# Back transform's set-up moved into the ring of graph products, second layer norm's moments taken tile by tile

### What does this kernel compute?

```python
# x: (16, 512, 128), adj: (512, 512)
x = _layernorm(x + lstm_windows(x, adj))
x = _layernorm(x + diffusion(x, adj))    # 8 steps: h + dt * (alph/2 * (adj @ h - h) + h @ w_eff - h + x0)
# third block:
deg = sum(A, 0) + sum(A, 1) - diag(A)
_, U = eigh(normalised laplacian of A)
agg = U.T @ x
out = relu(agg @ W1 + b1) @ W2 + b2
x = _layernorm(x + U @ out)
x = _layernorm(x + edge_attention(x))
```

### What was edited?

The set-up of `back_transform` becomes steps of `ORDER`, spread among the last eight diffusion steps (`q` = 3, `g` = 1 and 0): the taus as columns, the Gram products, the flip, eleven `raise` steps (squarings), six `join` steps (the growing inverse; each adds the old inverse by a product with the identity) and four `refl_t` steps. There are eleven slots for eight diffusion steps, so the last three slots stand behind the last diffusion step. ScalarE evicts these steps; GpSimd makes the mask, masks the Gram products and adds the identity to the first inverse. The moments of the second layer norm are taken by ScalarE right behind each eviction of a `g` = 0 step, four tiles at a time. `back_transform` begins with the transposes of the eigenvectors and goes straight on to the four blocks. Buffers that are dead by then are used again.

```diff
--- before.py
+++ after.py
@@ -957,6 +957,9 @@
         half = before_cube[:, 1152:1664]
         scaled, keep, part_of_M = (before_cube[:, 1664 + i * D:1664 + (i + 1) * D] for i in range(3))
         dcol = sb("dcol", [P, 1])
+        upper = size2[:].rearrange("p i w l -> p (i w l)")[:, 0:P].bitcast(F32)
+        pw = k.adj[:].rearrange("p c n -> p (c n)").rearrange("p (i t b m) -> p i t b m", i=2, t=2, m=P)
+        refl_t = k.u_t
         sq = k.vec[:, 0:2, :].rearrange("p c (n t) -> p (c n) t", t=2)
         rec = sb("rec", [P, 2, C])
         gam, mask = early, k.u
@@ -1002,6 +1005,8 @@
         tanh_ready = sem("tanh_ready")
         state_ready = sem("state_ready")
         bias_added = sem("gate_bias_added")
+        masked = sem("gram_masked")
+        inv_begun = sem("inv_begun")
         norm = Moments(nc, ctx, k, "0", home=spare[:, 2 * N:2 * N + 4 * C * B].rearrange("p (i t) -> p i t", i=4),
                        junk=state[:].rearrange("p i (t d) -> p (i t) d", d=D))
         block = ctx.enter_context(nc.Block())
@@ -1025,6 +1030,15 @@
                 ORDER += [(q, g, nt) for nt in range(C)]
                 if (q, g) == (0, 2):
                     ORDER.append(("bias", 0))
+        LEVELS = 7
+        SLOTS = [[("tau", 0), ("refl_t", 0)], [("gram", 0), ("refl_t", 1)], [("flip", 0), ("refl_t", 2)], [("refl_t", 3)]]
+        for j in range(1, LEVELS):
+            SLOTS.append([("raise", j, t) for t in range(1 if j == LEVELS - 1 else 0, 2)] + ([("join", j - 1)] if j > 1 else []))
+        SLOTS.append([("join", LEVELS - 1)])
+        tail = [step for step in ORDER if step[0] == B // 4 - 1 and step[1] < 2]
+        ORDER = ORDER[:len(ORDER) - len(tail)]
+        for n in range(max(len(SLOTS), len(tail))):
+            ORDER += (SLOTS[n] if n < len(SLOTS) else []) + ([tail[n]] if n < len(tail) else [])
         place = {step: n for n, step in enumerate(ORDER)}
         at = {}
         RATE = 5.0
@@ -1056,6 +1070,10 @@
                 return place["square", C - 1]
             if kind == "bias":
                 return place[("sum", 1) if i == 2 else ("bias", i + 1)]
+            if kind == "raise":
+                return place["raise", i - 1, 1] if i > 1 else place["flip", 0]
+            if kind == "join":
+                return max(place["raise", i, 1], place["join", i - 1] if i > 1 else -1)
             if kind in range(B // 4):
                 return max(place[other, kind * 4 + 3] for other in ("turn_x", "once", "twice"))
             return -1
@@ -1153,6 +1171,34 @@
                                 for c in range(C):
                                     last = pe.matmul(there, S3[:, c, nt * P:(nt + 1) * P], bias[:, (i + 1) % 2, c, :],
                                                      start=False, stop=(c == C - 1))
+                    elif kind == "tau":
+                        for b in range(C):
+                            last = pe.matmul(here[:, b:b + 1], k.tau[0:1, b * P:(b + 1) * P], k.ones[0:1, 0:1],
+                                             start=True, stop=True)
+                    elif kind == "gram":
+                        for b in range(C):
+                            for c in range(b, C):
+                                vb = k.refl[:, c, b * P:(b + 1) * P]
+                                last = pe.matmul(here[:, b * P:(b + 1) * P], vb, vb, start=(c == b), stop=(c == C - 1))
+                    elif kind == "flip":
+                        pe.wait_ge(masked, 1)
+                        for b in range(C):
+                            last = pe.transpose(here[:, b * P:(b + 1) * P], pw[:, 0, 1, b, :], k.ident[:])
+                    elif kind == "raise":
+                        old, t = (i - 1) % 2, step[2]
+                        for b in range(C):
+                            last = pe.matmul(here[:, b * P:(b + 1) * P], pw[:, old, 1 - t, b, :], pw[:, old, t, b, :],
+                                             start=True, stop=True)
+                    elif kind == "join":
+                        if i == 1:
+                            pe.wait_ge(inv_begun, 1)
+                        for b in range(C):
+                            there = here[:, b * P:(b + 1) * P]
+                            pe.matmul(there, pw[:, i % 2, 1, b, :], k.inv[:, b, :], start=True, stop=False)
+                            last = pe.matmul(there, k.ident[:], k.inv[:, b, :], start=False, stop=True)
+                    elif kind == "refl_t":
+                        for c in range(C):
+                            last = pe.transpose(here[:, c * P:(c + 1) * P], k.refl[:, c, i * P:(i + 1) * P], k.ident[:])
                     else:
                         q, g, nt = step
                         if (q, g, nt) == (0, 2, 0):
@@ -1287,10 +1333,33 @@
                         to, here = sums[:, i, :], here[0:1, :]
                     elif kind == "bias":
                         to = bias[:, i % 2, :, :].rearrange("p c d -> p (c d)")
+                    elif kind == "tau":
+                        act.activation(k.tau_col[:, 1, :], here[:, 0:C], ACT.Copy, scale=-1.0)
+                        to, here = k.tau_col[:, 0, :], here[:, 0:C]
+                    elif kind == "gram":
+                        act.wait_ge(free, place["tau", 0] + 1)
+                        for b in range(C):
+                            last = act.activation(pw[:, 0, 1, b, :], here[:, b * P:(b + 1) * P], ACT.Copy,
+                                                  scale=k.tau_col[:, 1, b:b + 1])
+                        last.then_inc(free, 1)
+                        yield
+                        continue
+                    elif kind in ("flip", "raise"):
+                        level, t = (0, 0) if kind == "flip" else (i % 2, step[2])
+                        if step == ("raise", 2, 0):
+                            act.wait_ge(inv_begun, 1)
+                        to = pw[:, level, t, :, :].rearrange("p b m -> p (b m)")
+                    elif kind == "join":
+                        to = k.tau[:]
+                    elif kind == "refl_t":
+                        to = refl_t[:, i, :]
                     else:
                         q, g, nt = step
                         to, here = held(q, g, nt), here.rearrange("p (b d) -> p b d", d=D)
                     act.copy(to, here).then_inc(free, 1)
+                    if kind in range(B // 4) and i == 0:
+                        act.wait_ge(free, n + 1)
+                        k.norm1.sums(act, [(nt, q * 4 + b) for b in range(4)])
                     if kind == "back" and i:
                         act.wait_ge(free, n)
                         norm.sums(act, by_batch[(i - 1) * C:i * C])
@@ -1369,6 +1438,14 @@
                     link(pool.tensor_scalar(part_of_M, power[:, n, :], dt * comb(n + i, i), None, ALU.mult))
                     link(pool.tensor_tensor(M[:, i, :], M[:, i, :], part_of_M, ALU.add))
             pool.nop().then_inc(M_ready, 1)
+            pool.wait_ge(free, place["gram", 0] + 1)
+            link(pool.affine_select(out=upper, in_=k.ones[:], compare_op=ALU.is_gt, fill=0.0, base=0,
+                                    pattern=[[1, P]], channel_multiplier=-1))
+            pool.tensor_tensor(pw[:, 0, 1, :, :], pw[:, 0, 1, :, :], upper.unsqueeze(1).broadcast_to([P, C, P]), ALU.mult)\
+                .then_inc(masked, 1)
+            pool.wait_ge(free, place["flip", 0] + 1)
+            pool.tensor_tensor(k.inv, pw[:, 0, 0, :, :], k.ident[:].unsqueeze(1).broadcast_to([P, C, P]), ALU.add)\
+                .then_inc(inv_begun, 1)
             pool.wait_ge(top_ready, 1)
             pool.partition_all_reduce(tops[:, 1:2], tops[:, 0:1], P, bass.bass_isa.ReduceOp.max).then_inc(tops_ready, 1)
 
@@ -1671,38 +1748,24 @@
 def back_transform(nc, k):
 
 
-    LEVELS = 7
     with ExitStack() as ctx:
         sb, ps, sem = allocators(nc, ctx)
-        tau_col = sb("tau_col", [P, C])
-        junk = sb("bjunk", [P, C, P])
-        upper = sb("upper", [P, P])
-        pw = sb("pw", [P, 2, C, P])
-        inv = sb("inv", [P, C, P])
-        refl_t = sb("refl_t", [P, C, N])
+        tau_col, inv, refl_t = k.tau_col[:, 0, :], k.inv, k.u_t
         scaled = sb("scaled", [P, N])
         solved = sb("solved", [P, N])
         area = ps("area", [P, 4, N])
         pe_done = sem("bt_pe_done")
         dve_done = sem("bt_dve_done")
-        consts = sem("bt_consts")
         dve_link = sem("bt_dve_link")
-        norm = Moments(nc, ctx, k, "1")
+        norm = k.norm1
         block = ctx.enter_context(nc.Block())
         ALL = [(c, b) for c in range(C) for b in range(B)]
 
         @block.scalar
         def _(act):
-            for first in range(0, C * B, 4):
-                norm.sums(act, ALL[first:first + 4])
             norm.act_root(act)
             norm.act_tiles(act, ALL)
 
-
-        @block.gpsimd
-        def _(pool):
-            pool.affine_select(out=upper[:], in_=k.ones[:], compare_op=ALU.is_gt, fill=0.0, base=0,
```

(68 more changed lines are left out.)

### What did one profiled run look like?

One profiled execution on the slowest core, in us unless ns is written; L12 is line 12 of the kernel. 1 busy time (PEld: TensorE's weight loads), 2 busy tenths in 40 slices (PEclk: granted clock), 3 DMA queues, 4 the chain that ended last, 5 costly groups with the idle time before them and its releaser, 6 DMA issues. The chain is left out here.

```text
span 4056.3 us, 69859 instructions
## 1 busy us (share of the span) xinstructions
PE 3395.3 (84%) x18245; PEld 2330.7 (57%) x18245; DVE 3229.0 (80%) x19438; ACT 1482.8 (37%) x5505; POOL 982.2 (24%) x3537
## 2 busy tenths in 40 slices
PE   3677878888888999999997589799778999779975
PEld 3665766666666777777776433443334666535633
DVE  6888988888888887787777799998899999723375
ACT  1333333333333333333333276454565111333305
POOL 2332332333333333332222265244500000000000
PEclk9955555555555555555555599799888999879967
DMA  3000000000000000000000000000000000000001
GB/s 84 2 2 2 2 2 2 1 2 1 1 2 1 1 1 1 1 1 1 1 1 1 1 1 1 1 1 1 1 1 1 1 1 1 1 0 1 1 0 42
DMA packets 14155, 17.13 MB, mean 4 GB/s; under 512 B 407, under 2 KB 10046, under 8 KB 13758
## 3 DMA queue, kind: packets, MB, share of 16 engines
q1 hardware_dynamic: 13758, 12.67, 1.1%
HBM read 8.47 MB, written 4.19 MB: 3 GB/s over the span
## 5 line engine op out<-in xcount | busy, mean ns | idle before, releaser
L579 POOL TENSOR_SCALAR x_scaled<-vwv,sc 128x4 f32<-128x4 f32 (+3 forms) x510 | 177.8, 349 | 1297.7 <-DVE y L455 858.0
L835 ACT ACTIVATE vwv<-v,sc 128x8 f32<-128x8 f32 (+3 forms) x510 | 153.5, 301 | 741.0 <-DVE sc L445 741.0
L1436 DVE SCALAR_TENSOR_TENSOR lanes<-lanes,rows,piv 128x60 f32<-128x60 f32 x1536 | 361.3, 281 | 6.0
L1444 DVE SCALAR_TENSOR_TENSOR piv<-piv,off,lanes 128x60 f32<-128x60 f32 x1536 | 357.3, 269 | 0.0
L737 PEld LDWEIGHTS totals<-pp_sum,ones 128*128 128x128 f32 x768 | 192.1, 311 | 277.9 <-DVE pp_sum L457 265.8
L685 PE MATMUL on_all<-x_on_pairs_sum,ones 128*128 128x4 f32 (+30 forms) x988 | 306.8, 404 | 49.5 <-ACT x_on_pairs_sum L848 23.8
L696 PEld LDWEIGHTS product<-x_parts,A_parts 128*128 128x128 f16 x7424 | 326.6, 115 | 36.9 <-DVE A_parts L389 24.1
L1090 PE MATMUL gate_ps<-h_sb,u 128*128 128x512 f32 (+1 forms) x504 | 317.2, 737 | 22.2 <-ACT gate L1260 22.2
L696 PE MATMUL product<-x_parts,A_parts 128*128 128x3 bf16 x7424 | 301.5, 168 | 24.2 <-DVE A_parts L389 23.1
L685 PEld LDWEIGHTS on_all<-x_on_pairs_sum,ones 128*128 128x128 f32 x988 | 247.8, 311 | 74.0 <-ACT x_on_pairs_sum L848 34.8
L737 PE MATMUL totals<-pp_sum,ones 128*128 128x2 f32 x768 | 223.8, 361 | 76.1 <-DVE pp_sum L457 71.3
(11 more groups left out here) (530 smaller groups left out, 8634.9 us busy)
## 6 DMA issues: line engine op xcount, KB each, us to landing
out_dram<-x_sb SPq DMA_DIRECT2D x4, 1024.0 KB, 7.0
adj_sb<-adj_dram SPq DMA_DIRECT2D x1, 1024.0 KB, 5.9
alpha<-L_gnn_alpha_train_dram SPq DMA_DIRECT2D x1, 256.0 KB
w<-L_gnn_Wg_dram SPq DMA_DIRECT2D x2, 64.0 KB
w<-L_gnn_W_dram SPq DMA_DIRECT2D x2, 64.0 KB
edge_row<-L_gnn_src_dram SPq DMA_DIRECT2D x1, 128.0 KB
edge_row<-L_gnn_dst_dram SPq DMA_DIRECT2D x1, 128.0 KB
x_sb<-x_dram SPq DMA_DIRECT2D x4, 0.5 KB, 10.5
```

The source lines that it names most:

```text
L579: link(pool.tensor_scalar(x_scaled[:, c0:C], x, tau, inv_nb, ALU.mult, ALU.mult))
L835: act.activation(vwv[:, c0:C, 2 + j, 0:3:2], v[:, c0:C].unsqueeze(2).broadcast_to([P, n, 2]), ACT.Copy, scale=tau).then_inc(vt_ready, 1)
L1436: pair(dve.scalar_tensor_tensor(out=term[:, way, :], in0=flat, scalar=rows[:, way, row:row + 1], in1=poly[:, b, way, s + 1, :], op0=ALU.su ...
L1444: pair(dve.scalar_tensor_tensor(out=poly[:, b, way, s + 2, :], in0=poly[:, b, way, s, :], scalar=off2[:, way, row:row + 1], in1=term[:, wa ...
```

### How long did it take before?

| | |
|---|---|
| time, median of 3 runs | 4053.24 us (4051.91 to 4054.67) |
| the profiled execution | 4058.05 us, its span 4056.3 us |
| TensorE matmul (PE) busy | 3395.3 us, 84% |
| VectorE (DVE) busy | 3229.0 us, 80% |
| ScalarE (ACT) busy | 1482.8 us, 37% |
| GpSimd (POOL) busy | 982.2 us, 24% |
| granted TensorE clock, mean of the span | 0.695 of full speed |

### Did it help?

Change in run time: -1.2%.

The changed kernel took 4006.49 us (median of 4 runs, 4001.14 to 4008.96) against 4052.57 us (median of 4, 4051.38 to 4054.67): a ratio of 0.9881, 95% interval 0.9869 to 0.9892. It is 46.1 us faster by the medians. In the profiled executions the span fell from 4056.3 to 4007.2 us, 49.1 us.

What follows compares the result with a forecast made beforehand. It took VectorE to end the eigenvector stage, then a 60.2 us TensorE-VectorE set-up to hold everything; 60 off less 12 paid gives 48 us, plus 3 for the clock: 4002 us, between 3993 and 4013.

Steps and rivals of the forecast that it cites:

- What is taken away: Back transform's set-up, from the end of the copy to u to the first block product: all 60.2 us leave the path.
- What is paid: End of the eigenvector stage: some 229 new TensorE passes, 25.7 us, partly swallowed by 17.3 us idle, plus 4 us waits: 12 us later.
- The clock: Start of the back transform: TensorE arrives from a busy stretch, so first products gain a little if the clock stays up; 3 us allowed.
- "Nothing is gained" by moving the moments: Back transform: ScalarE's moments leave it but were beside the path, so moving them gains nothing.
- The other side: Eigenvector stage's end: squarings wait behind evictions and moments, hiding nothing; 27 us more than before, about 4080 us; no chance given.

### Why was the prediction right?

The forecast was 4002 us, between 3993 and 4013, a gain of 51 us; the kernel takes 4006.5, and the gain is 46.1 us by the medians and 49.1 in the profiled executions. The main cause is the one it named: the back transform's set-up, a chain of TensorE and VectorE taking turns, left the path. From the first transpose of the eigenvectors to the first block product it is 4.4 us now instead of 66.1, and the eigenvector stage ahead is 12.2 us longer. One step of the forecast was wrong, on the moments, and it did no harm only because the change moved them as well.

- **What is taken away: the set-up's 60.2 us.** Right: the stretch shrank by 61.7 us, and the other 1.6 us are the sixteen transposes ahead, which take 1.94 us at a granted clock of 1.00 instead of 3.53 at 0.54, now that TensorE comes to them from a busy stretch.
- **What is paid: 25.7 us of products, 4 us of waits, less 17.3 us of TensorE's rest, 12 us.** Right: the stage got 12.2 us longer. From the start of the last four batches' products (3432.20 us; 3433.14 before) to the last join, TensorE takes 28.6 us more than it took before to its last diffusion product; 1.8 us of that are waits for evictions and the mask (0.91, 0.68 and 0.19), 26.8 us products (232 passes instead of the 229 forecast). The waits were overrated by some 2 us, the products underrated by 1. The step held because TensorE, and no longer VectorE, ends the stage: 3524.1 us against 3514.0.
- **The clock: 3 us allowed for the first products of the back transform.** A term that was mis-sized: the transposes gained 1.6 us, the block products nothing. Behind a wait of 2.43 us for VectorE's copy, the first block product's two passes took 1.85 us at a mean granted clock of 0.57, hardly less than the 2.08 us before; from the first block product to the next stage it is 53.6 us after and 53.1 before.
- **"Nothing is gained" by moving the moments.** This step failed. It read the path of the kernel before, on which ScalarE's 43.7 us of sums and 25 us of normalising lay beside 60 us of set-up. With the set-up gone, the back transform lasts 58 us, and these 69 us would have been its longest chain: with the set-up moved and the moments left in place it lasted 72 us, ScalarE busy for 70 of them, and the kernel took 4025.3 us. It was faster than before by 0.75% (ratio 0.9925), with the moments moved alone by nothing (0.9999), with both by 1.19% (0.9881): the moments are worth 0.44% by the ratios, 17.8 us, and 12.8 us by the traces of single executions, but only behind the other half of the change. That the sum came out is luck in this step: both halves were made, and had the moments stayed, the forecast would have missed.
- **The other side: the squarings don't hide, about 4080 us.** It did not come to this. With all of the set-up steps put behind the last diffusion step the kernel still took 4014.2 us (ratio 0.9897). That is 0.16%, 6.5 us, behind the full change, a difference not clear of the scatter, and by the traces 7.1 of the 10.9 us by which its eigenvector stage is longer are a pause of GpSimd that this order brought. There too the set-up began as soon as the diffusion's products were through, beside VectorE's last work. So spreading the steps among the diffusion's products is a small part of the gain. The two large parts stand in the traces. TensorE's rest of 17.28 us beside VectorE's tail is filled, and the set-up takes TensorE 28.6 us and a last wait of 0.9 where the chain took 60.2, which is 30.7 us less. One level of squaring and joining went from 7.22 us to 3.57: 2.39 us of waits on VectorE are gone, since ScalarE's evictions run beside TensorE's next products and the joins lie between the squarings, and the clock stays at 2.4 GHz. By the 0.112 us of a pass at full clock I estimate the clock at 2.1 us a level; the eight passes more (the sum with the old inverse went to TensorE, 32 passes instead of 24) take back 0.9. Waits and clock were not tried apart.

The Trainium skill, "Perfetto Trace Analysis", section "Optimization Strategy", says that a kernel whose most-contended engine changes over time may gain from interleaving its regimes, in addition to what is gained within each. The traces here agree on both counts: 17.28 us of rest on TensorE became 0.93, and the shortened chain gave more than that.

What stays open: how the gain of 42 us with all set-up steps behind the diffusion would split between the set-up and the moments. They were not tried apart in that order.

### What carries over to other kernels?

A ping-pong of two engines is best made a list for one of them: let a third engine evict, and put independent products between the links, so that the engine with the products hardly waits; and start it where that engine rests. Before a long chain is taken off the path, list what lay beside it: those stretches were free only as long as the chain was there, and the second longest becomes the price of the change unless it moves too. And a forecast of such a change should name the new master of each stage, here TensorE for the eigenvectors, and for the back transform ScalarE or the block products.

### What did the hardware show besides?

**GpSimd and VectorE held each other up.** GpSimd's masking of 128x512 numbers took 4.97 us in the changed kernel, and 1.25 us where VectorE was working on operations of four columns (a kernel with all set-up steps behind the last diffusion step). The changed kernel's GpSimd:

```profile
3454.72 4.97 POOL L1444 TENSOR_TENSOR adj_sb<-adj_sb,size 128x512 f32<-128x512 f32 x1
3461.16 3.45 POOL L1447 TENSOR_TENSOR tau<-adj_sb,ident 128x512 f32<-128x512 f32 x1 [1.48 <-ACT adj_sb L1359]
```

Its VectorE beside that:

```profile
3454.71 3.90 DVE L1673 SCALAR_TENSOR_TENSOR piv<-piv,off 128x2048 f32<-128x2048 f32 x1
...
3458.78 4.82 DVE L1675 SCALAR_TENSOR_TENSOR piv<-piv,off 128x2044 f32<-128x2044 f32 x1
3463.63 2.06 DVE L1679 TENSOR_TENSOR_SCAN early<-piv,u 128x512 f32<-128x512 f32 x1
3465.73 1.23 DVE L1680 TENSOR_TENSOR_SCAN neg<-piv,u 128x512 f32<-128x512 f32 x1
```

GpSimd's first product starts 0.01 us after the start of a VectorE operation and ends 1.1 us after that operation's end; the next VectorE operation is 0.83 us longer than before (4.82 us instead of 3.99), and the pair repeats with the second product (a scan of 2.06 us beside one of 1.23). VectorE lost 1.7 us in all and ended its stage at 3514.0 us, which cost nothing because TensorE ended it 10 us later. The Trainium skill, "SBUF — State Buffer", section "Who interferes with whom", says that the two engines share a pair of SBUF ports under an exclusive lock, and that a VectorE instruction with two SBUF inputs contends there with a GpSimd instruction that reads SBUF. The trace agrees: each product ends 1.0 to 1.1 us after the VectorE operation that was first, close to the 1.25 us that it takes undisturbed, and the VectorE operation behind that one is 0.83 us longer.

**GpSimd paused 7 us before the first scaling or product behind a `partition_all_reduce`.** In the kernel with the set-up steps behind the last diffusion step, the masking stood behind GpSimd's reduction, and it started 7.09 us after the mask was made; two MODIFY_POOL_CONFIG of GpSimd's sequencer stand at the start of that pause. The same pair and a pause of 7.0 to 7.5 us come before the first `x_scaled` operation behind the reduction near 48 us, in the traces of all five kernels, and each reduction near 48 us comes itself behind such a pair and a pause of 5.5 to 6.0 us. The changed kernel masks ahead of its reduction and pays nothing for it there: the pair stands at 3464.8 us, in 19.4 us in which GpSimd waits for VectorE.

**The same instructions took 46.8 to 53.0 us.** From the first block product to the last copy of the transposed result the back transform is the same list of products and copies in all these kernels. It took 53.01 us at a mean granted clock of 0.70 in the changed kernel, 52.46 at 0.75 before, 49.24 at 0.80 in the kernel with all set-up steps behind the last diffusion step, and 46.79 at 0.85 in a kernel in which only the moments were moved. Windows of these kernels over that stretch, in the same order (busy time of PE, PEld, DVE, ACT and POOL with instructions, granted clock, DMA, GB/s):

```profile
3529.40:3582.41 53.01, 37.27 (x64) 13.68 (x64) 14.79 (x15) 24.73 (x64) 0.00 (x0) 0.70 0.00 0
```

```profile
3579.84:3632.30 52.46, 36.73 (x64) 13.96 (x64) 14.98 (x16) 25.13 (x65) 0.00 (x0) 0.75 0.00 0
```

```profile
3540.29:3589.53 49.24, 33.49 (x64) 12.77 (x64) 14.79 (x15) 24.73 (x64) 0.00 (x0) 0.80 0.00 0
```

```profile
3580.80:3627.59 46.79, 31.04 (x64) 11.21 (x64) 14.79 (x15) 24.73 (x64) 0.00 (x0) 0.85 0.00 1
```

In this stretch TensorE works in bursts of 1 to 5 us between waits, and the same product of two passes took 2.08 us at a granted clock of 0.50 in one block of the changed kernel (3542.62 us) and 1.12 us at 1.00 in the next (3555.82 us), the clock's two levels of 1.2 and 2.4 GHz. So 6 us came and went there without any change in it; the changed kernel's own executions lie up to 7.8 us apart.
